# A graph-convolution kernel whose edge loops take four chunks at a time and fetch three row blocks of the four one by one

### What is the reference?

```python
def _egnn_conv(x, src, dst, edge_attr, W_msg, W_edge, W_root, b):
    msg = x[src] @ W_msg + edge_attr @ W_edge
    agg = jax.ops.segment_max(msg, dst, num_segments=x.shape[0])
    agg = jnp.where(jnp.isneginf(agg), 0.0, agg)
    return agg + x @ W_root + b

h = jnp.maximum(_layernorm(x, axis=-1), 0.0)
c1 = leaky_relu(_egnn_conv(h, src, dst, edge_attr_32, W1_msg, W1_edge, W1_root, b1))
c2 = leaky_relu(_egnn_conv(c1, src, dst, edge_attr_32, W2_msg, W2_edge, W2_root, b2))
return x + c2
```

### Which lines change?

The loops of SyncE, GpSimd, ScalarE and VectorE get a body of four chunks (a quad of two rounds), 14 quads per layer; TensorE's loop keeps its rounds of two chunks. Of the four blocks of group 6, step 3 in a quad, three are fetched row by row (the first, the second and the third chunk's) and GpSimd gathers only the fourth's. The first chunk's block of a layer's first quad is still gathered. The 384 rows of a quad are split evenly: each queue issues 48 per chunk, in four phases. `SYNC_FETCHES` and `SCALAR_FETCHES` list per phase (block, first row, count); on ScalarE one entry follows each of the four copies of a chunk. A phase begins fetching the next chunk's block after `await_block`. `row_ids` holds three blocks' ids, loaded once per quad and block.

```diff
+QUADS = ROUNDS // 2
...
-BATCH = 16
-IDS_PARTS = ((0, 72), (72, P))
-SYNC_FETCHES = (((0, 16, 0), (16, 16, 1), (32, 8, 3)), ((72, 16, 2), (88, 8, 3)))
-SCALAR_FETCHES = (((40, 8, 0), (48, 8, 0), (56, 8, 1), (64, 8, 1)), ((96, 8, 2), (104, 8, 2), (112, 8, 3), (120, 8, 3)))
+QUAD = 4
+ROW_BLOCKS = QUAD - 1
+SYNC_ROWS = (60, 64, 68)
+SYNC_FETCHES = (((0, 48, 12), (1, 0, 16), (1, 16, 16), (1, 32, 4)),
+                ((1, 36, 16), (1, 52, 12), (2, 0, 12), (2, 12, 12)),
+                ((2, 24, 16), (2, 40, 16), (2, 56, 12)),
+                ((0, 0, 16), (0, 16, 16), (0, 32, 16)))
+SCALAR_FETCHES = (((0, 112, 16), (1, 64, 11), (1, 75, 11), (1, 86, 10)),
+                  ((1, 96, 11), (1, 107, 11), (1, 118, 10), (2, 68, 12)),
+                  ((2, 80, 16), (2, 96, 16), (2, 112, 16)),
+                  ((0, 60, 13), (0, 73, 13), (0, 86, 13), (0, 99, 13)))
...
+        def wants(q, phase, b):
+            return not (b == 0 and (first_quad(q) if phase == 0 else last_quad(q)))
...
+        def await_block(eng, k, phase, b, layer):
+            m, half = 2 * k + phase // 2, phase % 2
+            if half:
+                eng.wait_ge(maxima_stored[0], 32 * (m + 1))
+            elif past(m):
+                eng.wait_ge(maxima_stored[1], 32 * m)
+            eng.nop(nofuse=True)
+            eng.wait_ge(steps_done, CHUNK * (2 * m + half) + 1)
+            eng.nop(nofuse=True)
+            eng.wait_ge(ids_in[b], 16 * ids_loads(k + 1 if b == 0 else k, layer, b))
...
# SyncE, edge_rounds
+                    phase = 2 * odd + half
+                    ahead = (phase + 1) % QUAD
+                    for fetch in SYNC_FETCHES[phase]:
+                        if fetch[0] == phase and wants(q, phase, phase):
                             fetch_rows(sp, fetch, sync_rows_in)
                     sp.wait_ge(hot_tile_ready, 2 * m + half + 2)
                     load_hot(bass.ds(2 * i + half + 2, 1), half)
...
+                    if ahead < ROW_BLOCKS and wants(q, phase, ahead):
+                        await_block(sp, k, phase, ahead, layer)
+                        for fetch in SYNC_FETCHES[phase]:
+                            if fetch[0] == ahead:
+                                fetch_rows(sp, fetch, sync_rows_in)
...
# GpSimd, gather_rounds
-                                if g == ROWWISE and HOT[g] == j and half == 0 and not first_round(i):
+                                if g == ROWWISE and HOT[g] == j and row_block(q, odd, half):
                                     continue
...
# ScalarE, hot_rounds, after each copy q of a chunk
                             nc.scalar.copy(hot_parts[:, q, :], hot_bank(half, q)).then_inc(hot_copied, 1)
+                            if q >= len(SCALAR_FETCHES[phase]):
+                                continue
+                            fetch = SCALAR_FETCHES[phase][q]
+                            if not wants(quad, phase, fetch[0]):
+                                continue
+                            if fetch[0] != phase and not awaited:
+                                await_block(act, k, phase, fetch[0], layer)
+                                awaited = True
+                            fetch_rows(act, fetch, scalar_rows_in)
...
# VectorE, own_messages, group 6
+                        if row_block(q, odd, half):
+                            loads = ids_loads(k, layer, b)
+                            dve.wait_ge(sync_rows_in[b], 16 * SYNC_ROWS[b] * loads)
+                            dve.wait_ge(scalar_rows_in[b], 16 * (P - SYNC_ROWS[b]) * loads)
```

More of the change, by code:

```diff
@@ L157, in build @@
         warm = sb("warm", [P, 1])
-        row_ids = sb("row_ids", [1, P], i32)
+        row_ids = sb("row_ids", [1, ROW_BLOCKS * P], i32)
         tile_row_i = sb("tile_row_i", [P, NODE_TILES], i32)
@@ L281, in build @@
         gathered = [sem(f"gathered{s}") for s in range(2 * CHUNK_GROUPS)]
-        sync_rows_in = [sem(f"sync_rows_in{b}") for b in range(4)]
-        scalar_rows_in = [sem(f"scalar_rows_in{b}") for b in range(4)]
-        ids_in = [sem("ids_in0"), sem("ids_in1")]
+        sync_rows_in = [sem(f"sync_rows_in{b}") for b in range(ROW_BLOCKS)]
+        scalar_rows_in = [sem(f"scalar_rows_in{b}") for b in range(ROW_BLOCKS)]
+        ids_in = [sem(f"ids_in{b}") for b in range(ROW_BLOCKS)]
         edge_ready = sem("edge_ready")
@@ L326, in rounds, with quads, first_quad, last_quad @@
             body(ROUNDS - 1, first + ROUNDS - 1)
[L328 to L332, removed]
+        def quads(eng, layer, body, after_first=None):
+            k = QUADS * layer
+            body(0, k, 0)
+            if after_first:
+                after_first()
+            body(0, k, 1)
+            with eng.Fori(1, QUADS - 1) as q:
+                body(q, q + k, 0)
+                body(q, q + k, 1)
+            body(QUADS - 1, k + QUADS - 1, 0)
+            body(QUADS - 1, k + QUADS - 1, 1)
+        def first_quad(q):
+            return isinstance(q, int) and q == 0
+        def last_quad(q):
+            return isinstance(q, int) and q == QUADS - 1
+        def wants(q, phase, b):
+            return not (b == 0 and (first_quad(q) if phase == 0 else last_quad(q)))
+        def row_block(q, odd, half):
+            b = 2 * odd + half
+            return b < ROW_BLOCKS and wants(q, b, b)
+        def ids_loads(k, layer, b):
+            return k - layer if b == 0 else k + 1
+        def await_block(eng, k, phase, b, layer):
[8 more added lines that the diff above has]
+            eng.wait_ge(ids_in[b], 16 * ids_loads(k + 1 if b == 0 else k, layer, b))
+            eng.nop(nofuse=True)
         def fetch_rows(eng, fetch, landed):
-            first, count, part = fetch
+            b, first, count = fetch
             _, rows = nc.values_load_multi_w_load_instructions(
-                row_ids[0:1, first:first + count], engines=[eng.engine],
+                row_ids[0:1, b * P + first:b * P + first + count], engines=[eng.engine],
                 min_val=0, max_val=NODE_ROWS - 1,
@@ L341, in fetch_rows @@
             for p, row in enumerate(rows, first):
-                eng.dma_start(ring_step(ROWWISE, HOT[ROWWISE])[p:p + 1, :], y_table[bass.ds(row, 1), :]
-                              ).then_inc(landed[part], 16)
+                eng.dma_start(ring_step(b % 2 * CHUNK_GROUPS + ROWWISE, HOT[ROWWISE])[p:p + 1, :],
+                              y_table[bass.ds(row, 1), :]).then_inc(landed[b], 16)
         def past(n):
@@ L403, in store_y, with load_ids, edge_rounds @@
                                  y_sb[:, half, 0:size * D]).then_inc(y_stored[half], 16)
-            def edge_round(i, m):
+            def load_ids(q, b):
+                sp.dma_start(row_ids[0:1, b * P:(b + 1) * P],
+                             hot_src[bass.ds(QUAD * q + b, 1), 0, BLOCKS * P:HOTS * P]).then_inc(ids_in[b], 16)
+            def edge_rounds(q, k, odd):
+                layer = edges_of[0]
+                i, m = 2 * q + odd, 2 * k + odd
                 for half in range(2):
[L407 to L410, removed]
+                    phase = 2 * odd + half
+                    ahead = (phase + 1) % QUAD
+                    for fetch in SYNC_FETCHES[phase]:
+                        if fetch[0] == phase and wants(q, phase, phase):
                             fetch_rows(sp, fetch, sync_rows_in)
@@ L413, in edge_round @@
                     load_hot(bass.ds(2 * i + half + 2, 1), half)
[L414 to L426, removed]
+                    if phase and not last_quad(q):
+                        load_ids(q + 1, phase - 1)
+                    if phase == 0 and first_quad(q):
+                        load_ids(0, 1)
+                        load_ids(0, 2)
+                    if ahead < ROW_BLOCKS and wants(q, phase, ahead):
[3 more added lines that the diff above has]
+                                fetch_rows(sp, fetch, sync_rows_in)
                     for first, end in ((0, CHUNK_FIRST), (CHUNK_FIRST, CHUNK)):
@@ L432, in edge_round @@
                     load_edges(bass.ds(2 * i + half + 2, 1), half)
+            edges_of = [0]
             for layer in range(2):
                 store_y(layer)
-                rounds(sp, layer, edge_round)
+                for half in range(2):
+                    sp.wait_ge(y_stored[half], 16 * in_half(NODES_DONE[layer], half))
+                edges_of[0] = layer
+                quads(sp, layer, edge_rounds)
             for half in range(2):
@@ L516, in gather_edges, with gather_rounds @@
                     pool.wait_ge(y_stored[half], 16 * in_half(NODES_DONE[layer], half))
-                def gather_round(i, m):
+                def gather_rounds(q, k, odd):
+                    m = 2 * k + odd
                     for half in range(2):
@@ L537, in gather_round @@
                                 ).then_inc(gathered[slot], 16)
-                rounds(pool, layer, gather_round)
+                quads(pool, layer, gather_rounds)
             def find_late_rows():
```

(40 more changed lines are left out.)

### Where does the old version spend its time?

How to read it: one execution, slowest core, us unless ns; L and a number is a source line. 1 busy time by engine, 2 the same in 40 slices (tenths; PEclk the granted TensorE clock), 3 DMA queues, 4 the chain that set the end, 5 groups by cost and what they waited for, 6 DMA issues and landing times. The chain is left out here.

```text
span 3533.8 us, 91927 instructions
## 1 busy us (share of the span) xinstructions
PE 3315.8 (94%) x25091; PEld 2623.9 (74%) x25091; DVE 3085.8 (87%) x5373; ACT 365.7 (10%) x803; POOL 2650.6 (75%) x2813
## 2 busy tenths in 40 slices
PE   6999999999999999999699999999999999999990
PEld 5777777777777777777477777777777777777770
DVE  9999999989898889899669988998989898988982
ACT  7200000000000000000120000000000000000000
POOL 7777777777777777777767777777777777777775
PEclk9999999999999999999799999999999999999995
DMA  6334333333333333334333333334333434343333
GB/s 205 114 110 115 111 114 112 113 112 113 112 113 112 113 112 113 112 113 113 116 80 113 113 112 113 112 113 112 113 112 113 112 112 113 112 113 112 113 113 106
DMA packets 193879, 402.53 MB, mean 114 GB/s; under 512 B 83582, under 2 KB 89406, under 8 KB 193566
## 3 DMA queue, kind: packets, MB, share of 16 engines
q1 hardware_dynamic: 96158, 254.38, 19.8%
q0 software_dynamic: 90752, 146.13, 19.7%
q10 hardware_dynamic: 6912, 1.34, 0.2%
HBM read 240.14 MB, written 161.46 MB: 114 GB/s over the span
## 5 line engine op out<-in xcount | busy, mean ns | idle before, releaser
L534 POOL DMA_INDIRECT ring<-y_table,meta_sb x2634 | 2496.1, 948 | 809.8 <-issue 799.4
L1175 PE MATMUL psum<-y_parts,search_space 128*128 128x288 bf16 x21952 | 2768.2, 286 | 3.7 <-DVE search_space L885 3.7
L1175 PEld LDWEIGHTS psum<-y_parts,search_space 128*128 128x128 bf16 x21952 | 2156.7, 99 | 526.3 <-DVE search_space L885 4.0
L885 DVE TENSOR_TENSOR search_space<-psum,tile_no 128x6272 bf16<-128x6272 bf16 x448 | 1530.1, 3416 | 1.2 <-ACT tile_no L775 1.1
L987 DVE SCALAR_TENSOR_TENSOR ring<-ring,cut 128x96 f32<-128x96 f32 x3135 | 990.7, 316 | 61.8
L962 DVE TENSOR_TENSOR ring<-ring,psum 128x288 f32<-128x288 f32 (+1 forms) x784 | 386.4, 493 | 244.3 <-DMA ring<-y_table,meta_sb 208.5
L1162 PE MATMUL psum<-w_edge_sb,ea 128*128 128x288 f32 (+1 forms) x1568 | 508.9, 441 | 7.9 <-DVE y_parts L873 6.4
L751 ACT COPY y_and_h<-psum 128x288 f32<-128x288 f32 x448 | 178.8, 399 | 2564.8 <-PE psum L1175 1465.5
L1162 PEld LDWEIGHTS psum<-w_edge_sb,ea 128*128 128x128 f32 x1568 | 267.9, 190 | 107.8 <-issue 8.2
L1171 PEld LDWEIGHTS psum<-w_edge_sb,ea 128*128 128x128 f32 x896 | 167.7, 190 | 110.7 <-ACT y_and_h L751 67.1
L969 DVE TENSOR_REDUCE ring<-y_and_h 128x96 f32<-128x288 f32 x448 | 213.3, 476 | 34.0 <-ACT y_and_h L751 33.7
(11 more groups left out here) (93 smaller groups left out, 337.9 us busy)
## 6 DMA issues: line engine op xcount, KB each, us to landing
maxima<-ring SPq DMA_DIRECT2D x112, 960.0 KB
ring<-y_table ACTq DMA_DIRECT2D x3456, 0.4 KB
ring<-y_table SPq DMA_DIRECT2D x3456, 0.4 KB
ea<-ea_t SPq DMA_DIRECT2D x114, 448.0 KB
maxima<-ring SPq DMA_DIRECT2D x112, 384.0 KB
ring<-y_table,meta_sb POOLq DMA_INDIRECT x2634
hot_sb<-hot_src SPq DMA_DIRECT2D x114, 256.0 KB
y_table<-y_and_h SPq DMA_DIRECT2D x18, 240.0 KB, 2.8
```

The lines of the kernel that those rows point to most:

```text
L534: pool.indirect_dma_start(out=ring_step(slot, j), out_offset=None, in_=y_table[:, :], in_offset=bass.IndirectOffsetOnAxis(ap=meta_sb[:, ha ...
L885: nc.vector.tensor_tensor(wide[:, q, :, :], hot_ids(half).bitcast(bf16)[:, q * P:(q + 1) * P].unsqueeze(1).to_broadcast((P, NODE_TILES, P) ...
L1175: last = nc.tensor.matmul(hot_bank(half, q), wide[:, q, k, :], y_parts[:, k, :, :].rearrange("p s d -> p (s d)"), start=False, stop=k == N ...
```

### How fast was the old version?

| | |
|---|---|
| time, median of 3 runs | 3538.06 us (3536.14 to 3538.46) |
| profiled execution, its own time | 3535.6 us |
| its span | 3533.8 us |
| TensorE (PE) busy | 3315.8 us, 94% |
| VectorE (DVE) busy | 3085.8 us, 87% |
| GpSimd (POOL) busy | 2650.6 us, 75% |
| ScalarE (ACT) busy | 365.7 us, 10% |
| single-row DMAs on ScalarE's and SyncE's queues | 3456 each |

### What happened to the run time?

Slower: a run takes 8.8% more time than it did.

| | before | after |
|---|---|---|
| time, median | 3537.1 us | 3846.76 us (3845.03 to 3850.13) |
| ratio, 95% interval | | 1.0877 [1.0858, 1.0896] |
| span of the profiled execution | 3533.8 us | 3844.3 us |
| TensorE / VectorE / GpSimd busy | 94 / 87 / 75% | 89 / 80 / 68% |
| indirect gathers in the edge loops | 2634 | 2606 |

The kernel became 8.8% slower, 310 us, or 11 us for each of the 28 passes of four chunks (12.5 us by the medians from branch to branch). The page after, in this order: the queue of instruction fetches, the chain that ended last, and the gathers and TensorE's small products with their idle time.

The account below looks back on a forecast made before the run. GpSimd's gathers were taken as the limit, 116 us per four chunks against TensorE's 114.6; 28 fewer gathers save 35 us, less perhaps a few microseconds at the layers' ends, giving 3506 us, range 3496 to 3534.

Parts of the forecast that it names:

- GpSimd sets the pace, and 28 gathers less are worth 35 us: Steady part of each layer: GpSimd's gathers remain the limit, 116 us per four chunks; 28 fewer at 1.25 us save 35 us.
- Thirteen rows between two of ScalarE's copies make 6.0 us: ScalarE's queue: eight rows between copies took 3.03 us, copies 4.1 us apart; thirteen rows would make that 6.0 us.
- Loops of four chunks cost nothing: Longer loop bodies on SyncE, GpSimd, ScalarE and VectorE: the prediction had no term for them and gave no size.
- SyncE's 192 rows take 89 of 116 us, so they fit: SyncE's queue: 40 rows took 18.58 us, so 192 per four chunks take about 89 of 116 us and fit.
- VectorE's slack absorbs a late copy: ScalarE's copy for VectorE comes 3.5 us late once per four chunks; VectorE's 4.5 us per round of gather waits absorbs it.
- The strongest way to the other side: ScalarE's delay is not absorbed: 28 x 3.5 = 98 us lost against 35 gained, about 3600 us; slower had chance 0.14.

### Why was the prediction wrong?

The main cause of the 310 us is that the change overfilled the instruction streams of ScalarE and SyncE, which the kernel's other engines wait for: these two took 58% of the chain of work that ended last, and GpSimd, which had set the pace, stood idle for 1132.8 us between its gathers instead of 809.8. Three costs were taken away one after the other. With ScalarE's groups of rows beginning at multiples of four, 130 us came back (3846.8 to 3716.5 us). With the loops of those two engines written out, so that no branch leads back, 126 us more (to 3590.8). With the 128 rows of one of the three blocks left out of each pass on top, 84 us (to 3506.9). From there to the kernel before (3535.5 us in the same run) it is 29 us in the other direction, the gain that was forecast as 35: 130 + 126 + 84 - 29 = 311. The shares belong to this order, since the costs share the same slack: with the branches kept, leaving out the rows was worth 173 us (3716.5 to 3543.8).

- **GpSimd sets the pace, and 28 gathers less are worth 35 us.** Right in kind: without the block's rows and the branch the kernel took 3506.9 us and a pass 116.2 to 116.5 us, where 116 had been forecast, and the gathers were worth 29 us (22 to 34 by the interval). That this time is the predicted 3506 us bears out this step alone. It is the gain of a kernel whose queues cost nothing; in the changed one GpSimd no longer set the pace.

- **Thirteen rows between two of ScalarE's copies make 6.0 us.** Mis-sized: the copies came 8.2 to 8.5 us apart. The forecast scaled a group of eight and added 0.38 us per row. That held for the rows (13 in 4.9 to 5.2 us) but not for the load of their numbers into registers, 0.72 us for eight before, 3.0 to 3.5 us for the groups of 13 that begin at rows 73, 86 and 99. The group of 13 that begins at row 60 loads in 1.20 us. Seven of ScalarE's 15 groups in a pass began off a multiple of four. Moving their borders so that every group began at a multiple of four, with the same rows and the same number of groups, halved the loads (30.8 to 15.4 us per pass) and gave back 130 us.

- **Loops of four chunks cost nothing.** The prediction did not price them, and this step is missing rather than mis-sized. A pass of ScalarE grew from 238 to 668 instructions, of SyncE from 248 to 690. Before, the branch back took 0.24 and 0.27 us and the instruction queue q14 had 31 packets in all; after, 2.9 and 3.9 us and 498 packets, 18 or 19 in each pass of the loops. The Trainium skill, "Runtime: NRT & Kernel Launch", section "Instruction fetch mechanics", says that most engines hold 512 instructions, in two blocks of 256, and that a branch to a place outside has to wait for a fetch. The trace agrees in kind: 238 and 248 instructions are looped over without fetches, 472 and more are not. But 472 recorded instructions are fewer than 512, so for these two engines the runs show only that the border lies between 248 and 472. Longer loops alone, in the kernel before, showed the same pauses (2.5 and 4.1 us) and cost nothing (3535.5 against 3534.8 us), because those queues had room: in the kernel before, SyncE waited for VectorE and for stores in 202.5 of 600 us. With the additional rows it had little (25.5 of 600 us once ScalarE's groups were aligned), and writing the loops out then gave back 126 us. The pauses are the larger part of that; the loops' arithmetic on the chunk's number went with them. With the block's rows left out, writing the loops out was still worth 37 us (3543.8 to 3506.9).

- **SyncE's 192 rows take 89 of 116 us, so they fit.** The 89 us were right: in the trace without the branch the row sections of a pass again sum to 89 us. What was left out is the rest of the same queue: in that trace a pass took 119.6 us, and of the other 31 us some 23 were stores, loads of the next chunks and row numbers, 8 were waits. So SyncE had 112 us of work in a pass, and with the branch and the loop's arithmetic 120 (all but 25.5 of 600 us, of a pass of 125.1), which is more than GpSimd's 116. Leaving 64 of SyncE's rows out, with the aligned groups and the branch pauses kept, brought the kernel from 3716.5 to 3562.4 us.

- **VectorE's slack absorbs a late copy.** It did not: in 600 us VectorE waited 94.8 us for ScalarE's copies, and GpSimd 61.1 us for VectorE. The copies were late 38 times in those 600 us, about eight times per pass, where one had been forecast.

- **The strongest way to the other side** was put at 3600 us: ScalarE's rows delaying VectorE, not absorbed. It named the place, but knew of one late copy per pass, of 3.5 us, and so came out 250 us short.

Two things stay open. A load of 11 numbers that begins at row 96, a multiple of four, took 3.13 us in the median and 1.39 us at best. A fetch of instructions is not what the trace shows beside it: a packet of q14 was on its way during only 2 of the 28 such loads, and these two were among the short ones (1.5 us in the median, the others 3.1). And with the waits TensorE's clock fell (the last section), which lengthened the products that the copies wait for (a block's 49 products took 7.3 us at 1094 us, where the clock was low for a part of them, and 6.2 in the kernel before); what part of the 310 us that is, no run separates.

### What carries over to other kernels?

An engine whose busy share is small can still be full: sum up all that stands in its instruction stream over one pass (DMA issues, register loads, stores, register arithmetic, waits, the branch), and compare that with the pass, before more is put there. Before a loop body is made longer, count its instructions per pass and look whether the profile has instruction fetches inside the loop; a pause at the branch is harmless only on an engine with slack. Row numbers that are loaded into registers were best cut at multiples of four here.

### What did the runs show of the hardware that was not expected?

- A load of 4-byte numbers from SBUF into ScalarE's registers took 0.72 us for 8, 0.96 for 12 and 1.20 for 16 of them when it began at a multiple of four numbers, and 2.36 for 10, 2.55 for 11 and 2.98 for 13 when it did not. A count that is no multiple of four, from a place that is one, added less: 11 numbers from row 64 took 1.40 us.
- The pause at the branch back was not the same in all kernels with bodies of four chunks, and not in step with the instructions per pass: on ScalarE 2.5 us with 472 of them, 2.9 us with 668 in the changed kernel, 4.1 us with the same 668 and aligned groups. What sets it is open.
- TensorE's products got slower with the waits: 292 ns each instead of 286 in the mean, with a granted clock of 0.957 of full speed over the span instead of 0.977. In the kernel before the clock stayed at the upper of its two levels (2.4 GHz) from 149 to 1705 us. In the changed kernel it fell to the lower one (1.2 GHz) 20 times between 300 and 1690 us, for 3.4 or 6.8 us each, and ahead of 17 of these falls TensorE had just stood idle for 1.9 to 3.8 us. Without the block's rows and the branch the mean was 0.979 again.
